# Returning sorted expert rows inside the selective scan, routing spread in small steps, fetches three sets ahead

### Which function is being tuned?

```python
h = layernorm(x) * (1 + ca) + sa
x = x + ga * attention(h)                      # layer 0: 16 query heads, 4 key heads, causal
h = layernorm(x) * (1 + cb) + sb
scores = softmax(h @ gate_w.T)                 # layer 0: 8 experts, width 176, two per token
topk_w, topk_idx = top_k(scores, 2); topk_w /= topk_w.sum()
x = x + gb * sum_e combine[:, e] * (silu(g_e) * u_e @ w2[e])      # g_e, u_e = split(h @ w1[e])
h = layernorm(x) * (1 + ca1) + sa1
x = x + ga1 * selective_scan_block(h)          # layer 1: conv, scan over 1024 steps, 16 states
h = layernorm(x) * (1 + cb1) + sb1
x = x + gb1 * (capacity_experts(h) + bias)     # layer 1: 8 experts, width 512, capacity 512, two choices
```

### Which lines change?

- **Routing.** Four phases, one for each batch. `route`, `weights`, `count`, `place` and the refinement of the deviations (`fine`) become generators: DVE takes up to 5 of their instructions behind each dense unit, 3 behind a sorted "sup" and 2 behind a "dn"; a step "flush" issues all that is left. Before the first unit batch 0 is now normed, scored and routed whole. The rank counts are copied out of PSUM first, so the PSUM bank is given back earlier. Two loads (`tri`, `blocks`) no longer stand in the semaphore that the first scores wait for. Register loads of expert numbers stand later, and one of them less.
- **Sends and fetches.** Sends of batch 1 stand at units 12, 14, 16, 18 (before 12, 14, 17, 19), those of batch 2 at pairs 0, 2, 5, 8 (before unit 21 and pairs 1, 4, 7), of batch 3 at pairs 12, 15, 18, 21 (before 9, 12, 15, 17). There are four buffers, SP fetches set n + 3, and stores set n - 1 behind it.
- **Return of rows.** Batch 1's 16 gathers are plain ones (into `got_rows`), at pairs 23 to 32, and GpSimd adds them to x by four 128 x 512 additions ("gain"). Batch 2's 16 gathers and batch 3's 16 are plain ones too and stand in the scan: 10 of batch 2 ahead of group 0, 6 in groups 0 to 5, batch 3's in groups 11 to 26. PE adds x and the two rows of a tile in PSUM by three matmuls with the identity ("join", 12 for 4 tiles, two steps for a batch), ACT copies the sum to x, DVE makes the statistics of 8 tiles at once ("sums"), ACT and DVE make the deviations ("rstd1", "dev1"). Batch 2: groups 8 to 11; batch 3: groups 28 to 31.

```diff
-PHASES = ((0, 1), (1, 2), (2, 4), (4, 6), (6, 8))
-NORMED_AT = {1: (0, 1, 2), 2: (2, 4, 5), 3: (4, 6, 7), 4: (7, 9, 10), 5: (9, 11, 12), 6: (17,)}
-CHOSEN_AT = {1: 2, 2: 7, 3: 12}
+PHASES = tuple((DENSE * b, DENSE * (b + 1)) for b in range(BATCH))
+NORMED_AT = {4: (3, 8, 9), 5: (5, 9, 10), 6: (14, 17), 7: (16, 19)}
+SENT_AT = {1: (12, 14, 16, 18), 2: (0, 2, 5, 8), 3: (12, 15, 18, 21)}
...
+    put(3, ("route", 1))
+    put(6, ("flush",), ("rstd", 1), ("exp", 1), ("count", 1))
+    put(7, ("flush",), ("rank", 1), ("weights", 1))
+    put(8, ("place", 1))
+    put(12, ("flush",), ("fine", 1), ("route", 2))
+    put(16, ("flush",), ("exp", 2), ("count", 2))
+    put(17, ("flush",), ("rank", 2), ("weights", 2), ("regs", 1))
+    put(18, ("place", 2))
...
+    put_among(23, ("gather", 0, 0))
+    put_among(26, ("gather", 0, 1))
+    put_among(28, ("gain", 0, 0))
+    put_among(29, ("gather", 1, 0))
+    put_among(31, ("gain", 0, 1))
+    put_among(32, ("gather", 1, 1))
+    put_among(33, ("sum", 0))
...
-    plan += [("gather", 2, 2), ("gather", 2, 3), ("sum", 2)]
-    plan += [("gather", 3, m) for m in range(4)] + [("sum", 3)]
-    return plan
+    return plan + [("gain", 1, 0), ("gain", 1, 1), ("sum", 1)]
...
         def vector(e):
+            small = []
+            def between(steps):
+                while steps and small:
+                    if next(small[0], "none") == "none":
+                        small.pop(0)
+                    else:
+                        steps -= 1
...
                     e.tensor_tensor(hid[k % 4][:, :], both[k % 2][:, :], ps_c[i % 2], ALU.mult).then_inc(hid_dve, 1)
+                    between(5)
...
             sets = (BATCH - 1) * SETS
-            for n in range(2):
+            for n in range(3):
                 fetch(n)
             for n in range(sets):
-                if n + 2 < sets:
+                if n % SETS == SETS - 2 and n + 2 < sets:
                     fetch(n + 2)
-                store(n)
+                if n + 3 < sets and (n + 3) % SETS:
+                    fetch(n + 3)
+                if n:
+                    store(n - 1)
+            store(sets - 1)
...
 def scan_plan():
+    joined = {}
+    for i in range(6):
+        joined[i] = [("gather", 2, 10 + i)]
+    for b, at in ((2, 8), (3, NG + 12)):
+        for i, step in enumerate((("join", b, 0), ("join", b, 1), ("sums", b), ("rstd1", b), ("dev1", b))):
+            joined.setdefault(at + max(i - 1, 0), []).append(step)
+    for i in range(2 * TPB):
+        joined.setdefault(11 + i, []).insert(0, ("gather", 3, i))
+    plan += [("gather", 2, i) for i in range(10)]
...
+                elif kind == "join":                                   # tensor
+                    b, n = key
+                    e.wait_ge(got[b % 2], 2 * 4 * 16 + 2 * TPB * 16)
+                    for j in range(4):
+                        i, to = 4 * n + j, bank[:, j * HID:(j + 1) * HID]
+                        e.matmul(to, ident[:, :], x[:, b * TPB + i, :], start=True, stop=False)
+                        e.matmul(to, ident[:, :], landed(0, i), start=False, stop=False)
+                        mm = e.matmul(to, ident[:, :], landed(1, i), start=False, stop=True)
...
+                elif kind == "sums":                                   # vector
+                    b, = key
+                    e.wait_ge(act.sem, act.at["join", b, 1])
+                    row_stats(e, x, stats, mv, range(b * TPB, (b + 1) * TPB), row_chain)
...
                 if kind == "norm":                                     # scalar
                     b, c = key
-                    e.wait_ge(nmr_dve, 1)
+                    e.wait_ge(nmr_dve, b)
...
+                elif kind == "gather":                                 # gpsimd
+                    b, i = key
+                    if i == 0 and b == 2:
+                        for r in stored:
+                            e.wait_ge(*r)
+                        e.wait_ge(*all_sent)
+                    elif i == 0:
+                        e.wait_ge(act.sem, act.at["join", b - 1, 1])
+                    e.indirect_dma_start(landed(*divmod(i, TPB)), None, sorted_out[b - 1][:, :],
+                                         bass.IndirectOffsetOnAxis(ap=sorted_slot[:, b - 1, i:i + 1], axis=0),
+                                         bounds_check=NBLOCK * P - 1, oob_is_err=True).then_inc(got[b % 2], 16)
```

More of the change, by code:

```diff
@@ L1343, in experts_plan @@
-    put_among(28, ("tap", 0))
-    for m, q in enumerate((20, 23, 26, 29)):
-        put_among(q, ("gather", 1, m))
-    for m, q in enumerate((32, 35)):
-        put_among(q, ("gather", 2, m))
-    plan = [("rstd", 0), ("norm", 0), ("out", 0), ("ln", 0), ("w", 0), ("score", 0), ("w", 1), ("scale", 0), ("route", 0), ("exp", 0),
-            ("out", 1), ("weights", 0), ("tr", 0), ("w", 2), ("scale", 1), ("rows", 0), ("rows", 1)]
+        put(at[1], ("ln", n))
+        if len(at) > 2:
+            put(at[2], ("score", n), ("back", n))
@@ new lines, in experts_plan @@
+    put_among(1, ("score", 6), ("back", 6))
+    put_among(2, ("score", 7), ("back", 7))
+    put_among(3, ("mod", 0), ("route", 3))
+    put_among(4, ("stats", 1))
+    put_among(6, ("flush",), ("rstd2",), ("exp", 3), ("count", 3))
+    put_among(7, ("flush",), ("rank", 3), ("weights", 3))
+    put_among(8, ("place", 3), ("regs", 2))
+    put_among(12, ("flush",), ("fine2",))
+    put_among(14, ("norm2", 0), ("mod", 1))
+    put_among(16, ("ln2", 0), ("mod", 2))
+    put_among(17, ("norm2", 1))
@@ new lines, in experts_plan @@
+    put_among(19, ("ln2", 1))
+    put_among(21, ("regs", 3))
+    put_among(28, ("tap", 0))
+    for b in (2, 3):
+        for m, q in enumerate(SENT_AT[b]):
+            put_among(q, ("send", b, 2 * m), ("send", b, 2 * m + 1))
+    put_among(23, ("gather", 0, 0))
[5 more added lines that the diff above has]
+    put_among(33, ("sum", 0))
+    plan = [("rstd", 0), ("norm", 0), ("norm", 1), ("out", 0), ("ln", 0), ("w", 0), ("score", 0), ("scale", 0), ("ln", 1), ("w", 1), ("score", 1),
+            ("route", 0), ("exp", 0), ("out", 1), ("weights", 0), ("tr", 0), ("tr", 1), ("w", 2), ("norm", 2), ("norm", 3), ("scale", 1),
+            ("rows", 0), ("rows", 1)]
@@ new lines, in gpsimd @@
+                    for i in range(4 * half, 4 * half + 4):
+                        e.indirect_dma_start(got_rows[:, k, i, :], None, sorted_out[0][:, :],
+                                             bass.IndirectOffsetOnAxis(ap=slot[:, 0, k * TPB + i:k * TPB + i + 1], axis=0),
+                                             bounds_check=NBLOCK * P - 1, oob_is_err=True).then_inc(got[half], 16)
+                elif kind == "gain":
+                    _, half, k = step
+                    ts = slice(TPB + 4 * half, TPB + 4 * half + 4)
+                    e.wait_ge(got[half], 2 * 4 * 16)
+                    if k:
+                        e.wait_ge(add_pool, DENSE + 2 * half + 1)
+                    e.tensor_tensor(x[:, ts, :], x[:, ts, :], got_rows[:, k, 4 * half:4 * half + 4, :], ALU.add).then_inc(add_pool, 1)
+                elif kind == "norm" and step[1] >= DENSE:
@@ L2280, in selective_scan @@
         stats_at = {}
-        shared = [step for step in plan if step[0] in ("turn", "z", "raw", "rep", "out", "turn3", "score", "back3", "count") or step[0] == "conv" and step[3] == TAPS - 1]
+        shared = [step for step in plan if step[0] in ("turn", "z", "raw", "rep", "out", "turn3", "score", "back3", "count", "join") or step[0] == "conv" and step[3] == TAPS - 1]
         turn = {step: i for i, step in enumerate(shared)}
```

283 lines of the change are left out of this document (168 added, 115 removed).

### What did one profiled run look like?

The page is one execution under the profiler, slowest core; times in us unless marked ns, Lnnn a source line. Parts: engine busy times, 40 slices in busy tenths (PEclk is TensorE's granted clock), DMA queues, the critical chain, the costliest instruction groups (busy, mean ns, idle before and its releaser), DMA issues. The chain is left out here.

```text
span 1905.7 us, 26684 instructions
## 1 busy us (share of the span) xinstructions
PE 1500.2 (79%) x8630; PEld 1028.2 (54%) x8630; DVE 1158.4 (61%) x2573; ACT 805.4 (42%) x1379; POOL 1375.1 (72%) x1162
## 2 busy tenths in 40 slices
PE   5799999999999999999999978788236764356960
PEld 3455555756566665567556577777112231135960
DVE  6866676566666666665665046454139999962224
ACT  2245444354443354443444534343047866423320
POOL 5588898788888888987897833546736667658376
PEclk7899999999999999999999989999668876667985
DMA  6233333321213112211211030235335545405322
GB/s 173 69 79 81 82 83 68 79 67 34 58 44 78 34 34 67 64 37 45 67 35 35 12 82 13 70 92 104 49 98 155 144 119 145 115 33 172 97 82 83
DMA packets 131856, 146.63 MB, mean 77 GB/s; under 512 B 15864, under 2 KB 91020, under 8 KB 131720
## 3 DMA queue, kind: packets, MB, share of 16 engines
q1 hardware_dynamic: 119176, 130.60, 27.4%
q0 software_dynamic: 12544, 14.34, 3.3%
HBM read 65.24 MB, written 29.42 MB: 50 GB/s over the span
## 5 line engine op out<-in xcount | busy, mean ns | idle before, releaser
L838 DVE CUSTOM_DVE_ANT_0 ring<-ring,mask 128x128 f32<-128x128 f32 (+7 forms) x512 | 383.7, 769 | 183.0 <-PE ring L700 182.4
L924 ACT ACTIVATE prob<-ring 128x512 f32<-128x512 f32 x576 | 315.2, 597 | 296.8 <-PE ring L715 293.3
L978 POOL TENSOR_TENSOR acc<-acc,prob 128x512 f32<-128x512 f32 x272 | 353.1, 1298 | 73.0 <-ACT prob L924 49.3
L731 PE MATMUL ps_o<-prob,v 128*64 128x256 f32 x2304 | 281.0, 385 | 4.0 <-issue 3.8
L700 PE MATMUL ring<-k,x 128*128 128x512 f32 (+3 forms) x768 | 250.3, 406 | 39.4 <-ACT prob L924 22.2
L714 PE MATMUL ring<-x,k 128*128 128x512 f32 x576 | 257.6, 447 | 24.8 <-DVE neg_m L838 15.4
L715 PE MATMUL ring<-x,k 128*128 128x512 f32 x576 | 229.8, 399 | 0.0
L700 PEld LDWEIGHTS ring<-k,x 128*128 128x128 f32 x768 | 136.6, 197 | 146.6 <-ACT prob L924 51.4
L731 PEld LDWEIGHTS ps_o<-prob,v 128*64 128x64 f32 x2304 | 154.0, 136 | 106.1 <-issue 38.8
L975 POOL TENSOR_TENSOR acc<-prob 128x512 f32<-128x512 f32 x144 | 184.0, 1278 | 8.7 <-ACT prob L924 7.3
L945 POOL TENSOR_TENSOR other<-other,sin 128x512 f32<-128x512 f32 x96 | 136.4, 1421 | 60.1 <-DVE other L817 59.6
(11 more groups left out here) (374 smaller groups left out, 2926.4 us busy)
## 6 DMA issues: line engine op xcount, KB each, us to landing
x<-other SPq DMA_DIRECT2D x256, 128.0 KB, 2.3
m_x_rep<-u_mem SPq DMA_DIRECT2D x59, 512.0 KB, 4.5
x<-rot SPq DMA_DIRECT2D x128, 128.0 KB, 2.3
sorted_in<-zeros SPq DMA_DIRECT2D x3, 1548.0 KB, 10.6
e_sorted<-sorted_in SPq DMA_DIRECT2D x18, 258.0 KB, 3.6
sorted_out<-e_hid SPq DMA_DIRECT2D x18, 256.0 KB
slots_in<-zeros SPq DMA_DIRECT2D x2, 2048.0 KB, 8.7
slots_out<-wo SPq DMA_DIRECT2D x16, 256.0 KB, 2.4
```

The source lines that it names most:

```text
L731: mm = e.matmul(ps_o[s * D:(s + 1) * D, qb % 2 * 2 * P:(qb % 2 + 1) * 2 * P], v[g % 2][:, kb, :], prob[i % NPROB][:, s * 2 * P:(s + 1) * 2 ...
L838: e.tensor_tensor_reduce(ps, ps, mask_1[:, SEQ - n:SEQ], 1.0, -3.0 * NEG, ALU.add, ALU.min, neg_m[g % 2][:, c, h, qb % QPC:qb % QPC + 1]). ...
L924: e.activation(prob[i % NPROB][:, :], banks(("s2",) + key, BANK), ACT.Exp, scale=-1.0).then_inc(s2_exp.sem, 1)
L978: e.tensor_tensor(total[:, :], total[:, :], tile[:, :], ALU.add).then_inc(summed.sem, 1)
```

### How long did it take before?

| | |
|---|---|
| runs | 1902.64 us median of 3 (1901.0 to 1905.13) |
| profiled execution | 1907.4 us; its span 1905.7 us |
| granted TensorE clock, mean | 0.897 |
| attention block | 0 to 1096 us |
| experts block | 1096 to 1399 us |
| scan block | 1399 to 1711 us |
| capacity experts | 1711 to 1906 us |
| busy over the span | PE 79%, POOL 72%, DVE 61%, ACT 42% |

### Faster or slower?

Run time went down by 2.5%.

The changed kernel takes 1858.0 us, the median of 4 runs (1856.4 to 1858.4), beside 1903.9 (1901.0 to 1909.4) of the kernel before on the same chip: a ratio of 0.975, interval 0.973 to 0.978. It is faster by 2.5%. The forecast was 1842.8 us with a range of 1822 to 1866: inside the range, 15 us above its point, and outside the forecast's own narrower range of 1834 to 1852. The profiled execution took 1858.4 us, 49.0 less than the 1907.4 of before; 59.8 less were forecast.

What follows compares the result with a forecast made beforehand. Bounds: PE in the experts, DVE in the scan, GpSimd's DMA issue in the gap. Terms -49.7 - 1.0 - 25.3 + 8.0 + 8.2 + 0 = -59.8 us gave 1847.6 profiled, 1842.8 median; range 1822 to 1866.

Steps and rivals of the forecast that it cites:

- The gap: After the last sorted pair: 3.8 us in place of 53.5, of which the barrier 2.7; -49.7 us.
- Rival 6: Before the scan: late gathers, gains or last store still hold the barrier, 6 to 10 us stay; 1851, chance 0.06.
- rivals 1: Experts block: routing does not fit between units, -12 in place of -25.3 us; 1856, chance 0.16.
- Rival 3: Scan: GpSimd becomes the bound, 22 groups at 4.5 us against 3.47 make 22 us; 1865, chance 0.06.
- (a): Experts block: with sets fetched three ahead, 10.0 of PE's 11.0 us of waits for them go.
- (b): Experts block: rank matmuls' 7.3 us wait for the mask scan falls to 1 us for each of three times; -4.3.
- (c): Experts block: waits behind "place" (3.3 + 2.3 us) go, its 12 instructions being spread and counts copied; -5.0.
- (d): Experts block, before the first unit: a 6.4 us load wait goes, batch work enters; first unit 2.0 us earlier.
- (e): Experts block: of 10.4 us lost to a lowered granted clock, 4.0 come back.
- Start of the scan: PE warm after a short pause saves 1.5 of ACT's 2.45 us wait, gathers cost 0.5; -1.0 us.
- Scan, DVE's new work: Two statistics of 8 tiles at 2.3 us each and two deviations at 1.7 each move into the scan; +8.0 us.
- Joins: Scan: DVE waits for the joins' copies, 3.2 us for batch 2 and 5.0 for batch 3; +8.2 us.

Runs made afterwards that it cites:

- fetch_two: The changed kernel with sets fetched two ahead instead of three, each fetch behind the store of the set before it, four buffers kept: 1870.5 us.
- rank_later: The changed kernel with PE's rank matmuls behind units 8 and 18 instead of 7 and 17, and behind pair 9 instead of 7: 1859.7 us.
- burst: The changed kernel with each run of DVE's small routing instructions in the experts block issued whole behind one unit, not 5, 3 or 2 at a time: 1866.8 us.
- norms_first: The changed kernel with GpSimd's two norms of batch 1 ahead of the third weight split and the second addition of attention's part to x: 1857.3 us.
- gathers_early: The changed kernel with batch 3's 16 gathers earlier, four behind group 9, then one a group up to group 21, instead of groups 11 to 26: 1854.7 us.
- scan_moves: The changed kernel with batch 2's statistics one group later and batch 3's gathers at groups 9, 9, 11, 12 and so on to 24: 1848.4 us.

### Why was the prediction right, and where it was not?

- **The gap (-49.7; measured -52.0).** Right, with its cause: gathers, gains and statistics fit where they were put. The barrier was priced 2.4 us too high. Rival 6 did not occur.
- **The range.** 1858.0 is outside the forecast's own 1834 to 1852. It lies inside 1822 to 1866 because rivals 1 and 3 were given room up to 1866, and neither occurred: that the range holds is in part luck. Of the signs that were named, the block was to be 75 us shorter (67.7 came), the scan 15 us longer (24.2), the wait for sets under 2 us (3.0) and that for the masks 3 us (4.5).
- **Experts, (a) fetches (-10.0; the wait fell by 8.0).** Right; fetch_two gives 9.3 us for the stage. The waits that stayed are for the first sets of batches 1 and 3 (1.1 and 1.9 us), as forecast in kind.
- **(b) rank waits (-4.3; nothing).** This step failed. I held that only DVE's routing stood ahead of the scan of the masks. What holds it is the silu: two table loads on ACT delay the unit's product (2.49 us in the timeline above), and the count stands behind that product. rank_later agrees: one unit later the waits were 1.1 us. No run takes a table load away.
- **(c) waits behind "place" (-5.0; -5.6).** Right in the number. The cause that was given, the spreading, is not what earns it: burst brought no wait for e_of back. Whether the new places of the steps or the earlier copy of the counts took these waits away, no run shows.
- **(d) before the first unit (-2.0; -4.4)** was too small by 2.4. But I said that I had walked the new order, and did not see that 3.4 us of norms stand ahead of an addition that DVE waits for: the waits of 3.5 and 2.0 us in the first two units come from that, where before one of 2.4 stood. norms_first shows 3.3 us of it.
- **(e) clock (-4.0; +1.9).** By the mean clocks, the dense part lost 81.7 x 0.04 = 3.3 us before and 84.9 x 0.10 = 8.5 after, the sorted part 138.2 x 0.05 = 6.9 and 123.6 x 0.03 = 3.7. I took the clock for something that rises as waits go; the waits that stay or are new lower it just as much. This term (5.9 off), (b) (4.3) and the new waits of (d) (3.1) are the steps that failed; with the rest they make 12.3 us, more than the 9.6 that the block is short, so some of them overlap. In size it is near rival 1, but not by its mechanism: rival 1 had DVE's routing too long for the units, and what PE waits for is DVE's statistics behind GpSimd's addition, and the silu.
- **Start of the scan (-1.0; +0.8).** This step failed. PE had stood only 2.0 us, and still the granted clock was 0.5 from 1329.8 to 1333.2 and the first 12 matmuls took 6.9 us (7.4 before; 6.8 to 8.4 in the other kernels). ACT's first wait fell by 0.4 us and not by 1.5, and nothing of it is left at DVE's second delta, 18.0 us into the block in both kernels. The 0.8 us are DVE's wait for the spread copy of u ahead of its first product, 1.6 us where it was 0.8; the forecast had 0.5 for it.
- **Scan, DVE's new work (+8.0; +8.1).** Statistics 2.3 for each, as forecast. The deviations lengthened their groups by 2.6 and 2.0 us instead of 1.7 each, and those of batch 1 became 1.1 cheaper: 3.5 for 3.4.
- **Joins (+8.2; +12.1).** Batch 2 right (3.6). Batch 3: mis-sized, landing by 1.5 us and joins by 2.1 us of clock (7.5 for 5.4), about the 3.5 by which it was short. gathers_early and scan_moves remove it by placing the gathers alone.
- **GpSimd's gathers (0; +1.2).** Nearly right. Of the 22 groups with a gather 15 keep 3.48 to 3.50 us, and groups 21, 22 and 26 take what they took before. But each gather leaves GpSimd some 0.12 us later, under 0.1 was forecast: its product begins 0.16 us behind the first half scan of group 25 before and 1.35 now, and so it meets batch 3's delta on DVE (2.88 us of it above, 1.37 before). That group takes 6.7 us instead of 5.5. Rival 3's long issue exists, 1.86 us beside this delta; rival 4, that a gather stops DVE, would have shown in the 15 groups.
- **Not forecast, in the scan:** +0.3 in group 35, where L1116, of the choice of experts, lasts 0.57 us instead of 0.27 beside GpSimd's product, and +0.9 in group 37, where DVE waits 1.5 us for ACT's copy of x (L2780) instead of 0.7. With these the groups' +22.7 are accounted for: 8.1 + 12.1 + 1.2 + 1.2.
- **Not forecast, in the last block:** -4.2 in the capacity experts. The 13 profiled executions of the other kernels have 188.4 to 190.7 us there, the one of before 193.8; the code is the same. Of it 3.6 us lie behind PE's last product, where GpSimd works through its 64 gathers: they have a mean of 1048 ns (1076 before) and 45.0 us of idle time before them (47.4). Why is open.

### What carries over to other kernels?

When a wait is removed, ask what stands next in every in-order list: the rank matmuls moved, and GpSimd's sends behind an unrelated addition became the bound. Give a shared port its place in the schedule: small SBUF instructions of DVE belong in GpSimd's pauses. That was worth 6.7 us of the groups here, by leaving out two of four calls and letting one of the others issue two instructions. Of the 14 long ones in the changed kernel 8 are TENSOR_SCALAR, with one tensor as input, so that not only those with two inputs are meant. And judge edits of a few microseconds by the stage that they touch, since the median hid gains of 2 to 4 us that added up, with the others, to 32 (1858.0 to 1826.0).

### What did the runs show of the hardware that was not expected?

- A DVE instruction that waits for GpSimd is sometimes not let in between two GpSimd products that follow each other without a pause: 5.33 us over two products of 2.35 and 2.34 in gathers_early, 3.93 us (L1116 at 1582.48) in the changed kernel. Sometimes it is: L2680 at 1401.54, 1.19 us. What decides is open.
- Three small DVE instructions that began beside a gather or send with a product right behind it lasted to the end of that product or of the next (2.52, 2.94 and 5.33 us); L1116, begun beside the same send as the second of them but 0.26 us earlier (1635.37), took 0.23.
- Waits of PE of 2.3, 2.6 and 3.5 us were each followed by some 7 us near the lower clock; behind the wait of 2.0 us that ended at 1122.42 the clock stayed at 1.00.
- Indirect gathers of 128 rows landed after 2.5 to 5.9 us in the scan (median 3.8), where the same form in the last block had 2.5 to 3.8 (median 2.6).
